# Storing the normalised images to DRAM chunk by chunk instead of group by group

### What is the reference?

```python
x = x + _L0_conv_ref(_gn(x), ...)      # 3x3 conv, 1x1 conv, batch norm, relu, clip
x = x + _L1_conv_ref(_gn(x), ...)      # deformable conv
# in _L1_conv_ref
offset = conv2d(x, w_off, b_off, STRIDE, PAD)
return deform_conv2d(x, offset, w, b)
# in deform_conv2d, for each of 9 taps
py = base_y[None, :, None] + ki * DIL + off[:, k, 0]
px = base_x[None, None, :] + kj * DIL + off[:, k, 1]
samples.append(bilinear_sample(x_t, py, px))
out = jnp.einsum('kbhwc,ock->bohw', sampled, weight.reshape(O, C, K * K))
```

### What does the change do?

In the loop over the chunks of group 0, ScalarE issues the store of the normalised chunk behind each relu. The last two chunks and the frame above the group follow behind the loop. For group 1 the two frames and four chunks go first, and then one chunk for each turn of the loop. Whoever waited for a group waits for the sum of its transfers. A transfer of a chunk takes `CHUNK * PITCH` elements of 4 bytes (3712 bytes) from each partition.

```diff
-            sp.wait_ge(g1_stored[0], 16)
+            sp.wait_ge(g1_stored[0], 16 * (NCH + 1))
...
-            sp.wait_ge(g1_stored[1], 16)
+            sp.wait_ge(g1_stored[1], 16 * (NCH + 2))
...
-            pool.wait_ge(g1_stored[0], 16)
+            pool.wait_ge(g1_stored[0], 16 * (NCH + 1))
             nc.gpsimd.memset(rows.rearrange("p b t n -> p (b t n)"), 1.0).then_inc(ones_set, 1)
...
-            def store_normalised(g):
-                act.wait_ge(normed, (G + g + 1) * NCH)
+            def store_normalised(g, n):
+                act.wait_ge(normed, (G + g) * NCH + n + 1)
+                own = bass.ds(g * LEN + (n * CHUNK + FRAME) * PITCH, CHUNK * PITCH)
+                act.dma_start(g1_dram[:, own], images[:, own]).then_inc(g1_stored[g], 16)
+
+            def store_frames(g):
                 act.wait_ge(frame_clear, FRAMES + g + 1)
-                own = slice(g * LEN, (g + 1) * LEN + g * FRAME * PITCH)
-                act.dma_start(g1_dram[:, own], images[:, own]).then_inc(g1_stored[g], 16)
+                for edge in range(g, G if g < G - 1 else G + 1):
+                    own = slice(edge * LEN, edge * LEN + FRAME * PITCH)
+                    if edge in (g, G):
+                        act.dma_start(g1_dram[:, own], images[:, own]).then_inc(g1_stored[g], 16)
...
                     relu(NCH + 2 + 2 * j + a, a)
+                    store_normalised(0, 2 * j + a)
             copy_offsets(SECOND, 0)
             deviation(3 + G, moments[:, 1, 1:2], 1)
             copy_offsets(SECOND + 1, 1)
-            store_normalised(0)
+            for n in range(SECOND, NCH):
+                store_normalised(0, n)
+            store_frames(0)
             act.wait_ge(blank_clear, 2)
             for n in range(NCH):
-                if n == NCH - EARLY + 1:
-                    store_normalised(G - 1)
+                if n == 0:
+                    store_frames(G - 1)
+                for ready in range(n and n + EARLY - 1, min(n + EARLY, NCH)):
+                    store_normalised(G - 1, ready)
                 copy_offsets((G - 1) * NCH + n, n % 2)
...
-            act.wait_ge(g1_stored[1], 16)
+            act.wait_ge(g1_stored[1], 16 * (NCH + 2))
             lay(0)
...
-            dve.wait_ge(g1_stored[1], 16)
+            dve.wait_ge(g1_stored[1], 16 * (NCH + 2))
             lay(0)
```

### What does the profiler show before the change?

One profiled execution on the slowest core, in us unless ns is written; L12 is line 12 of the kernel. 1 busy time (PEld: TensorE's weight loads), 2 busy tenths in 40 slices (PEclk: granted clock), 3 DMA queues, 4 the chain that ended last, 5 costly groups with the idle time before them and its releaser, 6 DMA issues.

```text
span 1489.8 us, 71586 instructions
## 1 busy us (share of the span) xinstructions
PE 1253.4 (84%) x30612; PEld 774.4 (52%) x30613; DVE 921.2 (62%) x1215; ACT 583.6 (39%) x755; POOL 685.3 (46%) x511
## 2 busy tenths in 40 slices
PE   0799999902999499879999999999999999999922
PEld 0355455500333133336767677777776676777711
DVE  4466755467666344345767677767777776777752
ACT  1000000022211022024666666666666666665411
POOL 3455454302664386713555555454545555454000
PEclk9999999955999799987999999999999999999965
DMA  9910000046455622766898989888988989889300
GB/s 247 332 61 0 0 0 0 0 154 222 132 168 169 231 70 62 201 169 101 151 163 150 160 154 162 149 161 153 157 156 150 162 150 162 157 160 150 55 13 7
DMA packets 212399, 193.72 MB, mean 130 GB/s; under 512 B 168536, under 2 KB 188082, under 8 KB 212118
## 3 DMA queue, kind: packets, MB, share of 16 engines
q1 hardware_dynamic: 211254, 178.92, 58.2%
q10 hardware_dynamic: 528, 13.70, 2.2%
q0 software_dynamic: 592, 0.83, 0.2%
HBM read 97.89 MB, written 95.51 MB: 130 GB/s over the span
## 4 chain that ended last, share of the span: by engine, by line
PE 47%; DMA 22%; SPq 15%; issue 8%; DVE 5%; ACT 1%; POOL 1%; ACTq 1%; DVEq 1%; POOLq 0%
PE ps L1335 31%; DMA w_scratch<-images 9%; DMA images<-w_scratch 9%; PE ps L1397 6%; PE ps L1375 6%; SPq L506 6%; SPq L526 4%; SPq L516 2%; PE ps L1387 2%; DMA early<-in_x 2%; DMA l_scratch<-mixing 1%; DMA images<-in_x 1%; PE ps L1360 1%; SPq L436 1%; POOL mixing L684 1%
## 5 line engine op out<-in xcount | busy, mean ns | idle before, releaser
L1335 PE MATMUL ps<-mixing,kernels 128*128 128x448 f32 (+1 forms) x1344 | 517.1, 548 | 116.2 <-POOL mixing L684 116.1
L1335 PEld LDWEIGHTS ps<-mixing,kernels 128*128 128x128 f32 (+1 forms) x1344 | 226.5, 169 | 405.6 <-issue 274.8
L684 POOL TENSOR_TENSOR mixing<-images 128x560 f32 (+1 forms) x224 | 275.1, 1259 | 283.2 <-PE ps L1335 131.3
L1387 PE MATMUL ps<-images,early 32*32 32x108 f32 x18560 | 261.3, 264 | 16.7 <-DVE mixing L1198 8.1
L1387 PEld LDWEIGHTS ps<-images,early 32*32 32x32 f32 x18560 | 229.3, 103 | 58.8 <-issue 51.3
L707 POOL COPY windows<-strips 128x640 f32<-128x640 f32 x116 | 81.7, 736 | 368.5 <-PE ps L1360 356.2
L1397 PE MATMUL ps<-images,w 64*64 64x224 f32 x4176 | 242.3, 361 | 0.0
L1169 DVE COPY images<-ps 128x720 f32<-128x720 f32 x177 | 160.8, 908 | 115.8 <-PE ps L1375 114.9
L787 ACT ACTIVATE early<-ps,chan 128x448 f32<-128x448 f32 (+1 forms) x56 | 35.4, 632 | 469.8 <-PE ps L1335 456.8
L1164 DVE COPY images<-ps 128x648 f32<-128x648 f32 x174 | 158.0, 908 | 83.7 <-PE ps L1387 78.5
L992 DVE TENSOR_TENSOR early<-early,ps 128x448 f32<-128x448 f32 (+1 forms) x112 | 64.4, 616 | 232.7 <-PE ps L1335 232.7
(11 more groups left out here) (104 smaller groups left out, 721.8 us busy)
## 6 DMA issues: line engine op xcount, KB each, us to landing
w_scratch<-images SPq DMA_DIRECT2D x232, 135.0 KB
images<-w_scratch SPq DMA_DIRECT2D x232, 135.0 KB
strips<-g_scratch SPq DMA_DIRECT2D x29, 581.0 KB, 6.0
kernels<-x_scratch SPq DMA_DIRECT2D x58, 232.0 KB, 5.6
x_scratch<-images SPq DMA_DIRECT2D x28, 464.0 KB, 2.8
images<-in_x SPq DMA_DIRECT2D x8, 1568.0 KB, 15.7
early<-in_x SPq DMA_DIRECT2D x28, 448.0 KB, 3.8
out<-mixing SPq DMA_DIRECT2D x55, 224.0 KB, 4.0
```

The lines of the kernel that those rows point to most:

```text
L684: nc.gpsimd.tensor_tensor(mixed[:, a, i, :].rearrange("p (r x) -> p r x", r=LINES), lines(images, g, n, one), lines(images, g, n, other), ...
L1335: mm = pe.matmul(conv_ps[a][0:m, i, :], kernel, mixed[:, a, i, ky * W // 2:ky * W // 2 + HALFC], start=(ky == 0), stop=(ky == 2))
L1387: mm = pe.matmul(dst, turned[q, w, c], hats[q, at:at + SLOTS], start=True, stop=True)
```

### What were the times without the change?

| | |
|---|---|
| time, median of 3 (lowest to highest) | 1492.57 us (1489.98 to 1493.15) |
| the profiled execution's own time / its span | 1491.62 us / 1489.8 us |
| TensorE busy over the span | 1253.4 us, 84% |
| VectorE, ScalarE, GpSimd busy | 921.2, 583.6, 685.3 us |
| granted clock of TensorE, mean | 0.937 |
| GpSimd's mixing (L684), mean of one | 1259 ns, 4 for each chunk |
| DMA | 193.72 MB, mean 130 GB/s; 212399 packets |
| stores of the normalised images, group 0 and group 1 | 6612.0 KB and 6728.0 KB, issued at 495.97 and 620.82 us |

### What was expected?

TensorE was taken as the limit while GpSimd feeds it, except between the groups. Up to 15 us gained, less about 3.5 us given back, made about 11.5 us: 1481 us predicted, range 1476 to 1487.

### Did it help?

The edit saved 0.76% of the run time.

| | before | after |
|---|---|---|
| median (lowest to highest) | 1492.86 us (1489.98 to 1494.84), 4 runs | 1481.71 us (1479.11 to 1483.98), 4 runs |
| the profiled execution's own time / its span | 1491.62 / 1489.8 us | 1483.98 / 1482.1 us |
| ratio | | 0.9924, 95% interval 0.9903 to 0.9945 |

The kernel is 11.15 us faster. Of all the executions told of here three took far longer than the others of their kernel (1701.81, 2103.31 and 4047.55 us); the ratios leave them out, and the medians of the experiments do not.

What follows compares the result with a forecast made beforehand.

Steps and rivals of the forecast that it cites:

- The main cause: Between the image groups GpSimd waits for group 0's store; takings lie 27.19 us apart, 18.2 us too many.
- The landing of the last chunks: At group 0's end two chunks and a frame, issued from 495.97, land near 500.5; GpSimd is released 13.4 us earlier.
- the first chunk at full speed: Group 1's first chunk perhaps takes 9.02 us instead of 10.7; with GpSimd's earlier release, up to 15 us gained.
- the give-back of 3.5 us ahead of the third chunk: In group 1, reach work starts only 7 us earlier, so TensorE waits about 3.5 us for GpSimd's complement.
- the second store brings nearly nothing: Group 1's store, at 620 us, should gain nearly nothing, since TensorE kept working through it.
- The slower side: Chunk stores collide with offset stores and input loads; group 0's 14 chunks grow 1.5 us each, 21 us; slower: 0.03.

### Why was the prediction right in size, and which of its terms missed?

**The main cause holds.** The kernel is 11.15 us faster because the store of image group 0 ends 12.9 us earlier, and GpSimd waits for that end before it may mix lines for group 1. The prediction read the gap between the groups as this wait: 27.19 us between two takings (VectorE's first instruction on a convolved chunk) where 9.02 is usual. It forecast a gain from the store's earlier end. The gap fell to 13.78 us. With the early chunk stores of group 0 alone the ratio was 0.9911 (0.988 to 0.9941), with those of group 1 alone 1.0019 (0.9997 to 1.0041), and the whole change gave 0.9924 (0.9903 to 0.9945). So the 11.15 us come from group 0. They come from the time of issue and not from cutting the store up as such: group 0's same 15 transfers, issued all at the end and with group 1 in one transfer, gave 1.002 (0.9997 to 1.0043).

**The landing of the last chunks.** I took two transfers and a frame, issued from 496 us, and estimated their landing near 500.5, 13.4 us earlier. GpSimd was released at 500.93, 12.9 us earlier. TensorE's pause of "some 3 us" behind that came out at 2.91.

**Missed: the first chunk at full speed.** I allowed 1.7 us for a first chunk of group 1 without the lower clock. That did not come. TensorE paused only 2.91 us, up to 503.97, and the clock fell all the same, when it was working again (windows of the kernel after; the clock is the third number from the end, 0.50 is 1.2 GHz):

```profile
502.00:504.00 2.00, 0.03 (x1) 0.03 (x1) 1.85 (x4) 0.00 (x0) 2.00 (x3) 1.00 1.02 403
504.00:506.00 2.00, 2.00 (x4) 0.76 (x5) 0.67 (x2) 0.00 (x0) 2.00 (x2) 0.71 0.98 365
506.00:508.00 2.00, 2.00 (x4) 0.73 (x3) 0.00 (x0) 0.00 (x0) 2.00 (x3) 0.50 0.71 188
508.00:510.00 2.00, 2.00 (x6) 0.71 (x5) 0.00 (x0) 0.00 (x0) 2.00 (x3) 0.94 0.14 38
```

From TensorE's start to VectorE's taking the chunk took 514.95 - 503.97 = 10.98 us, as slow as the 10.78 of before. The same stretch at a clock of 1.00 is 9.28 us (the third chunk of the kernel after, 524.36 to 533.64). The forecast compared with 9.02, the distance of two takings, so that its 1.7 us could have been 1.5 at most.

**Missed: the give-back of 3.5 us ahead of the third chunk.** A second path leads through the offsets of group 0: SyncE stores them and loads them back, ScalarE makes reach values of them, and GpSimd complements these before it mixes the third chunk of group 1. I forecast that TensorE would wait 3.5 us for it. The path itself was read well. Offset loads were issued from 509.90 ("near 510"), reach work ran from 515.77 ("near 516.5"), and GpSimd's complement ended at 522.96. But TensorE lost only 0.65 us there, because the slow first chunk kept it busy until 523.9. Of the 2.85 us charged too much, that chunk accounts for 1.7; the rest is about the release of GpSimd 0.5 us later, and the reach work 0.7 us earlier, than forecast.

The 1.7 us of the clock therefore cancel, and not by luck: GpSimd's mixing for the third chunk began at 523.17, right behind the complement, and TensorE followed at 524.36. By these rows (an estimate, no run shows it) a fast first chunk would only have waited there longer. I credited it and then charged its wait.

That this path would cap the gain was shown by moving GpSimd's wait and memset behind two chunks in the kernel before: TensorE's 16.52 us pause went, and one of 12.83 us came ahead of the third chunk, for a gain of only 0.23% (0.04 to 0.42). In the kernel before, SyncE's loads on this path waited 9.4 us for the small offset stores that had gone out beside the large store; in the kernel after that wait is 2.4 us.

**Missed: the second store brings nearly nothing.** In the profiles, one of each kernel, the chunk stores of group 1 cost about 1 us. From the last taking of group 0 to the last of group 1 lie 140.19 us with both groups by chunks and 139.00 with group 0 alone; 153.08 with group 1 alone and 152.29 before. The measured times do not resolve this (0.9911 and 0.9924 overlap). Small effects oppose. Chunk stores of group 1 share the DMA engines with the weight store that GpSimd waits for:

| from the first issue of the weight store to GpSimd's weighing | us |
|---|---|
| group 1 in one transfer: the kernel before; group 0 by chunks; chunks of group 0 issued at the end; GpSimd's wait moved | 5.08; 5.35; 5.69; 5.32 |
| group 1 by chunks: the kernel after; group 0 in one transfer | 6.40; 6.67 |

That is about 1.2 us lost. The first chunk stores of group 1 also lie beside the offset stores of group 0's last chunk: the offset loads went out 6.0 us behind the first issue of these (503.48 to 509.49), and 5.0 us with group 1 in one transfer, where TensorE did not pause ahead of the third chunk at all. Against both, the offset stores near the end of the pass no longer stand behind 6.7 MB. These are SyncE's queue lines of the kernel before, then after:

```profile
628.00 14.41 SPq L469 DMA_DIRECT2D l_scratch<-mixing  x3
```

```profile
616.95 1.82 SPq L469 DMA_DIRECT2D l_scratch<-mixing  x3
```

It helps by 0.37 us in the pair of profiles, since VectorE's wait there (6.64 us before) hardly reached TensorE; with group 0 alone by chunks the large store of group 1 cost 1.6 us at this place.

**The slower side.** I feared 1.5 us for each chunk of the first group from collisions with offset stores and input loads. Input loads did land later in that pass (4.6 us instead of 3.7), at 204 GB/s instead of 150 over 370 to 480 us, but TensorE was busy 110.00 of 110.00 us in both. The room in each chunk absorbed it:

```profile
370.00:480.00 110.00, 110.00 (x294) 41.90 (x293) 72.34 (x118) 20.11 (x25) 69.37 (x48) 1.00 0.50 150
```

```profile
370.00:480.00 110.00, 110.00 (x294) 41.80 (x293) 73.02 (x119) 20.67 (x25) 69.76 (x48) 1.00 0.63 204
```

In sum the pass over group 1 and the gap ahead of it got 12.10 us shorter (11.42 counted from the start of the span), where the prediction had 11.5. The last chunk of group 0 happened to take 1.2 us more in the profile after. The same shows in the kernels with all chunks issued at the end and with GpSimd's wait moved, where no chunk had been stored by then, so it does not belong to the change.

### What carries over to other kernels?

When a buffer may be reused only after a large store, look at when its first pieces are final; store each then, while the limiting engine is busy anyway, and only the last piece's landing is left to wait for. Smaller transfers as such gained nothing here: issued together at the end they landed later than the single one. A store that nobody waits for early is better left alone: cutting up group 1's cost about 1 us in the profiles. Before a gain is booked, follow every consumer of the store, since the second path decides how much of the first is paid out, and carry the clock and the waits through as one timeline instead of adding terms.

### What did the runs show of the hardware?

- A large store split in 15 transfers of up to 464 KB and issued in one go landed later than as a single one: 22.7 us against 17.9 for 6.6 MB, with 297 to 407 GB/s in its stretches against 423 to 434. ScalarE's queue took 17.55 us for 14 issues, one in 1.25 us, which for 464 KB is about 379 GB/s, so the issues went at the pace of the transfers. Part of the difference can be the offset stores beside it: in 500 to 504 us, up to their issue at 503.56, the chunks moved 407 GB/s against 423. The Trainium skill, DMA: Bandwidth & Descriptors, section Bandwidth, advises transfers of at least 1 MiB for at least 75% of the peak. The two traces agree in direction (22.7 against 17.9 us).
- One packet per partition (about 52 KB each for group 1) starves another queue: three issues of offset stores took SyncE 14.41 us beside it and 1.82 us once the store went by chunks of 3.7 KB per partition. Between the groups SyncE waited 9.4 us for offset stores that had gone out beside the 6.6 MB store, and 2.4 us in the kernel after. The Trainium skill, DMA: Bandwidth & Descriptors, section Queues, rings and completion order, says that each DMA engine takes turns between queues packet by packet. The traces are what that rule would give, but no run changed the packet size alone.
- TensorE's clock was at 1.2 GHz in 506 to 508 us after a pause of only 2.91 us, and the next chunk took 10.98 us instead of the 9.28 of a chunk at full clock. It was still at full clock in 502 to 504 us and fell when TensorE had resumed. With group 1 in one transfer a pause of 2.86 us was followed by the same 10.98. A pause cut from 16.52 us to 2.91 kept the whole cost of the slower clock.
